# Transposing wo on VectorE and by DMA instead of on TensorE, in a conditional-attention kernel

**Trace summary.** How to read it: one execution, slowest core, us unless ns; L and a number is a source line. 1 busy time by engine, 2 the same in 40 slices (tenths; PEclk the granted TensorE clock), 3 DMA queues, 4 the chain that set the end, 5 groups by cost and what they waited for, 6 DMA issues and landing times.

```text
span 443.6 us, 13487 instructions
## 1 busy us (share of the span) xinstructions
PE 435.1 (98%) x5876; PEld 349.7 (79%) x5876; DVE 282.9 (64%) x354; ACT 129.5 (29%) x207; POOL 129.9 (29%) x80
## 2 busy tenths in 40 slices
PE   7899999999999999999999999999999999999997
PEld 6787776888878888788887888788887788888876
DVE  2739995588537865378635885468844686457742
ACT  2327353134132331324113340313413232123300
POOL 3103450165003630056200670017500463015600
PEclk9999999999999999999999999999999999999999
DMA  6964422433233332414324241243320313200242
GB/s 188 313 184 104 110 47 52 105 79 93 84 85 67 94 117 72 100 41 105 106 50 103 61 114 72 49 108 88 105 79 20 80 39 98 74 3 1 73 121 95
DMA packets 40059, 39.70 MB, mean 89 GB/s; under 512 B 9042, under 2 KB 25794, under 8 KB 40002
## 3 DMA queue, kind: packets, MB, share of 16 engines
q1 hardware_dynamic: 39106, 37.90, 32.4%
q10 hardware_dynamic: 672, 0.84, 0.7%
q0 software_dynamic: 224, 0.12, 0.1%
HBM read 13.66 MB, written 8.39 MB: 50 GB/s over the span
## 4 chain that ended last, share of the span: by engine, by line
PE 91%; DVE 3%; POOL 1%; ACT 1%; DMA 1%; ACTq 1%; issue 1%; DVEq 0%
PE work L811 54%; PE work L852 19%; PE score L894 5%; PE av L911 5%; PE score L774 3%; PE av L811 2%; DMA w_sb<-in_L_cond_weights_dram 1%; POOL prob L339 1%; PE work L824 1%; ACT x L372 1%; DVE rowmax L584 1%; DVE turned_x L552 1%; DVE prob L577 1%; POOL prob L334 0%; DVE wvT_l L525 0%
## 5 line engine op out<-in xcount | busy, mean ns | idle before, releaser
L334 POOL TENSOR_TENSOR prob<-prob,rowmax 128x1024 f32<-128x1024 f32 x32 | 61.4, 1920 | 249.2 <-DVE rowmax L584 249.2
L339 POOL TENSOR_TENSOR prob<-prob,rowinv 128x1024 f32<-128x1024 f32 x32 | 62.9, 1965 | 28.6 <-DVE rowinv L590 28.5
L588 DVE TENSOR_REDUCE rowsum<-prob 128x16 f32<-128x1024 f32 x32 | 39.0, 1218 | 22.6 <-ACT prob L418 22.6
L811 PE MATMUL work<-wvT_h,x1T_l 128*128 128x512 f32 x124 | 49.3, 398 | 0.2 <-DVE wvT_l L525 0.2
L577 DVE TENSOR_TENSOR prob<-score,mask 128x1024 f32<-128x1024 f32 x32 | 38.6, 1210 | 16.4 <-PE score L894 16.4
L372 ACT ACTIVATE KT<-work 128x512 f32<-128x512 f32 x30 | 17.9, 598 | 104.6 <-PE work L811 104.0
L811 PE MATMUL work<-wvT_h,x1T_h 128*128 128x512 f32 x124 | 48.4, 390 | 0.0
L811 PE MATMUL work<-wvT_l,x1T_h 128*128 128x512 f32 x124 | 48.3, 390 | 0.0
L811 PE MATMUL work<-x1T_h,wqT_l 128*128 128x512 f32 x116 | 47.5, 410 | 0.3 <-DVE x1T_l L557 0.3
L811 PE MATMUL work<-x1T_h,wkT_l 128*128 128x512 f32 x120 | 47.0, 392 | 0.0
L811 PE MATMUL work<-x1T_l,wkT_h 128*128 128x512 f32 x120 | 46.7, 389 | 0.0
(11 more groups left out here) (124 smaller groups left out, 679.4 us busy)
## 6 DMA issues: line engine op xcount, KB each, us to landing
probT<-probT SPq DMA_DIRECT2D x64, 128.0 KB, 2.3
out_dram<-x SPq DMA_DIRECT2D x31, 256.0 KB, 2.0
x_sb<-in_x_dram SPq DMA_DIRECT2D x30, 256.0 KB, 4.5
x1T<-turned_x SPq DMA_DIRECT2D x112, 64.0 KB
prob<-in_L_cond_Wk_dram SPq DMA_DIRECT2D x2, 512.0 KB, 7.2
x<-in_L_cond_Wv_dram SPq DMA_DIRECT2D x1, 1024.0 KB, 7.2
x<-in_L_cond_Wo_dram SPq DMA_DIRECT2D x1, 1024.0 KB, 6.2
attnT_h<-V SPq DMA_DIRECT2D x16, 64.0 KB, 2.6
```

The lines of the kernel that those rows point to most:

```text
L334: nc.gpsimd.tensor_tensor(prob[:, c], prob[:, c], broadcast(rowmax, c), ALU.subtract).then_inc(shifted, 1)
L339: nc.gpsimd.tensor_tensor(prob[:, c], prob[:, c], broadcast(rowinv, c), ALU.mult).then_inc(normed, 1)
L588: nc.vector.reduce_sum(rowsum[:, c, :], prob[:, c], AX_X).then_inc(summed, 1)
L811: last = nc.tensor.matmul(bank, left[a](c), right[b](c), start=(n == 0), stop=(n == 3 * C - 1))
```

**Old kernel.**

| what | value |
|---|---|
| median of 3 runs | 444.94 us (444.45 to 445.54) |
| the profiled execution: its time, its span | 445.32 us, 443.6 us |
| PE busy | 435.1 us (98%) |
| DVE, ACT, POOL busy | 282.9, 129.5, 129.9 us |
| mean of one ACT copy KT<-work, 128 x 512 | 598 ns |
| granted TensorE clock | 1.00 of full speed |

**Computes.**

```python
def _L0_cond_ref(x, conditions, weights):
    w = weights[conditions]
    return jnp.einsum('bct,bcd->bdt', x, w)

def _L1_cond_ref(hidden_states, attention_precision, Wq, Wk, Wv, Wo):
    b, s, _ = hidden_states.shape
    def proj(x, W):
        y = jnp.einsum('bsd,ed->bse', x, W)
        return y.reshape(b, s, NHEAD, HEAD_DIM).transpose(0, 2, 1, 3)
    q = proj(hidden_states, Wq)
    k = proj(hidden_states, Wk)
    v = proj(hidden_states, Wv)
    beta = jnp.minimum(attention_precision, 4.0)[:, None]
    q = q * beta
    scores = jnp.einsum('bhqd,bhkd->bhqk', q, k) / np.sqrt(HEAD_DIM)
    causal = jnp.tril(jnp.ones((s, s), dtype=bool))
    scores = jnp.where(causal, scores, jnp.finfo(scores.dtype).min)
    attn = jax.nn.softmax(scores, axis=-1)
    out = jnp.einsum('bhqk,bhkd->bhqd', attn, v)
    out = out.transpose(0, 2, 1, 3).reshape(b, s, D_MODEL)
    return jnp.einsum('bsd,ed->bse', out, Wo)

x = x + _L0_cond_ref(x, itok_B_1_198, L0_cond_weights)       # x: 64 x 64 x 512, weights 200 x 64 x 64
x = x + _L1_cond_ref(x, cond_1[:, None, :], Wq, Wk, Wv, Wo)  # 512 x 512 each, 16 heads of 32
```

**Patch.** wo's transposes on TensorE are gone. VectorE turns wo in 32 x 32 blocks into probT, SyncE moves the blocks into the third x1 buffer after those of wv and before those of x1, and the split into high and low halves is done in the second group. The conditional weights of the second group are all loaded by GpSimd, and the third group's loads are issued behind x1's moves. GpSimd clears probT only after wo's blocks have left it. probT's first moves of the first group are issued by ScalarE, which also copies V's last tile in place of VectorE. v0 waits for wv's low half chunk by chunk. The loops over groups on ScalarE and VectorE are unrolled. Left out below are renamed helpers (turned_high, turned_low and turn_weight do for wo, too, what wv_hi, wv_lo and turn_wv did), semaphores and the unrolled loops.

```diff
@@ -34,15 +34,13 @@
 
 
     FIRST = {"wq0": 0, "wq1": 1, "q0": 0, "wk0": 3, "q1": 2, "wk1": 1, "k0": 0, "wq2": 3, "k1": 2, "wq3": 1, "q2": 0,
-             "wk2": 3, "q3": 2, "wk3": 1, "k2": 0, "k3": 2, "wo0": 3, "v0": 0, "wo1": 1, "v1": 2, "wo2": 3, "v2": 0,
-             "wo3": 2, "v3": 1}
+             "wk2": 3, "q3": 2, "wk3": 1, "k2": 0, "k3": 2, "v0": 0, "v1": 1, "v2": 0, "v3": 1}
     STEADY = {f: n % 2 for n, f in enumerate("q0 k0 q1 k1 q2 k2 q3 k3 v0 v1 v2 v3 o0 o1 o2 o3".split())}
     BANKS = 4
 
     HIGHS = [f for f in FIRST if f[0] == "w"]
 
     W0_SP, W0_ACT, W0_POOL = (2, 4), (0, 1, 6), (3, 5, 7)
-    W1_SP, W1_POOL = (0, 1, 2, 3), (4, 5, 6, 7)
 
     class Section:
 
...
@@ -201,9 +199,30 @@
                              cond_w[bass.ds(s, 1)].rearrange("o c d -> (o c) d")).then_inc(loaded, 16)
 
 
+
         turned_wv = V[:].rearrange("q p d -> q (p d)").rearrange("q (j c b) -> q j c b", c=C, b=B32)
 
-        moved_wv = attnT_h[:].bitcast(F32)
+        turned_wo = probT[:].rearrange("q c h k -> q (c h k)")[:, 0:C * D].rearrange("q (j c b) -> q j c b", c=C, b=B32)
+        turned_w = {"wv": turned_wv, "wo": turned_wo}
+        moved_w = {"wv": attnT_h[:].bitcast(F32), "wo": gens[2][:, :, :]}
+
+        def move_turned(engine, to, turned, moved):
+
+            for k in range(R):
+                for i in range(R):
+                    engine.dma_start(to[k * B32:(k + 1) * B32, :, i * P:(i + 1) * P],
+                                     turned[i * B32:(i + 1) * B32, k:R * C:R, :, :].rearrange("q c p b -> q c (p b)")
+                                     ).then_inc(moved, 16)
+
+        def move_prob_on(engine):
+            for b2 in range(2):
+                q0, q1 = b2 * HALF, b2 * HALF + B32
+                engine.dma_start(probT[q0:q0 + B32, :, 2, :], probT[q1:q1 + B32, :, 1, :]).then_inc(probT_moved, 16)
+                engine.dma_start(probT[q0:q0 + B32, :, 0, :], probT[q0:q0 + B32, :, 1, :]).then_inc(probT_moved, 16)
+
+        def move_weight(engine, k):
+            engine.wait_ge(w_turned[k], C)
+            move_turned(engine, moved_w[k], turned_w[k], w_moved[k])
 
         block = ctx.enter_context(nc.Block())
 
@@ -220,30 +239,15 @@
                 for b in batches:
                     load_one_w(sp, g, b, loaded[b])
 
-            def move_turned(to, turned, moved, features=range(R)):
-
-                for k in features:
-                    for i in range(R):
-                        sp.dma_start(to[k * B32:(k + 1) * B32, :, i * P:(i + 1) * P],
-                                     turned[i * B32:(i + 1) * B32, k:R * C:R, :, :].rearrange("q c p b -> q c (p b)")
-                                     ).then_inc(moved, 16)
-
-            def move_x1T(g, features=range(R)):
+            def move_x1T(g):
                 sp.wait_ge(x1_turned, g * PAIRS).then_inc(moving, 1)
                 if not (isinstance(g, int) and g == 1):
                     sp.wait_ge(x1T_low, g * C)
-                move_turned(x1T, turned_x1, x1T_moved, features)
-
-            def move_wv():
-                sp.wait_ge(wv_turned, C)
-                move_turned(moved_wv, turned_wv, wv_moved)
+                move_turned(sp, x1T, turned_x1, x1T_moved)
 
             def move_prob(g, n):
                 sp.wait_ge(turned, g * C + 2 * n + 2)
-                for b2 in range(2):
-                    q0, q1 = b2 * HALF, b2 * HALF + B32
-                    sp.dma_start(probT[q0:q0 + B32, :, 2, :], probT[q1:q1 + B32, :, 1, :]).then_inc(probT_moved, 16)
-                    sp.dma_start(probT[q0:q0 + B32, :, 0, :], probT[q0:q0 + B32, :, 1, :]).then_inc(probT_moved, 16)
+                move_prob_on(sp)
 
             def store(sec, g, gen, p):
                 sp.wait_ge(emptied[sec.bank(f"o{p}")], sec.filled(f"o{p}")).then_inc(storing, 1)
@@ -266,18 +270,15 @@
                 g = sec.g
                 if sec.first:
                     sp.wait_ge(layer_full, 2)
+                    sp.dma_start(raw["wo"], w_chunks["wo"]).then_inc(raw_loaded["wo"], 16)
                     load_x(1)
-                    load_w(1, W1_SP, [w_loaded] * GB)
-                    sp.dma_start(raw["wo"], w_chunks["wo"]).then_inc(raw_loaded["wo"], 16)
-                    move_wv()
+                    move_weight(sp, "wv")
+                    move_weight(sp, "wo")
+                    move_x1T(1)
 
                     sp.wait_ge(layer_full, 4)
                     load_x(2)
-                    load_w(2, range(1), [w_loaded] * GB)
-                    move_x1T(1, range(R - 1))
-                    move_prob(0, 0)
-                    move_x1T(1, range(R - 1, R))
-                    load_w(2, range(1, GB), [w_loaded] * GB)
+                    load_w(2, range(GB), [w_loaded] * GB)
                     return
                 move_prob(g - 1, 1)
                 if g + 2 < G:
...
@@ -324,8 +324,6 @@
             nc.gpsimd.affine_select(out=tri[:, :], in_=tri[:, :], compare_op=ALU.is_ge, fill=MASKED, base=0,
                                     pattern=[[-1, P]], channel_multiplier=1).then_inc(tri_ready, 1)
 
-            nc.gpsimd.memset(probT[:, :, 0, :], 0.0).then_inc(probT_zero, 1)
-
             def broadcast(t, c):
                 return t[:, c, :].unsqueeze(2).to_broadcast([P, SLOTS, S])
 
@@ -343,11 +341,15 @@
                 for c in range(0, C, 2):
                     shift(g, c)
                     shift(g, c + 1)
+                    if isinstance(g, int) and g == 0 and c == 0:
+
+                        pool.wait_ge(w_moved["wo"], 16 * R * R)
+                        nc.gpsimd.memset(probT[:, :, 0, :], 0.0).then_inc(probT_zero, 1)
                     normalise(g, c)
                     normalise(g, c + 1)
 
             pool.wait_ge(layer_full, 2)
-            for b in W1_POOL:
+            for b in range(GB):
                 load_one_w(pool, 1, b, w1_loaded[b])
             section(0)
             with pool.Fori(1, G - 1) as g:
...
@@ -394,11 +396,8 @@
                     act.wait_ge(y_moved, (g - GENS + 1) * (16 * PAIRS) + 16)
                 copy(gens[gen][:, p, :], score[:, p, :]).then_inc(x1_copied, 1)
 
-            def x1T_hi(g, c, after=None):
+            def x1T_hi(g, c):
                 if c == 0:
-                    if after is not None:
-
-                        act.wait_ge(full[after.bank("v3")], after.filled("v3"))
                     act.wait_ge(x1T_moved, g * (16 * R * R))
                 copy(x1T_h[:, c, :].rearrange("q (p i b) -> q i p b", p=PAIRS, b=B32),
                      x1T[:, c, :].rearrange("q (i p b) -> q i p b", p=PAIRS, b=B32)).then_inc(x1T_high, 1)
@@ -432,7 +431,7 @@
                 weight_high(sec, "wq", 3)
                 weight_high(sec, "wk", 2)
                 for c in range(C):
-                    wv_hi(c)
+                    turned_high("wv", c)
                 for p in range(PAIRS):
                     x1_copy(1, 1, p)
                 weight_high(sec, "wk", 3)
@@ -440,27 +439,34 @@
                 k_copy(sec, 2)
                 exp(0, 1)
                 k_copy(sec, 3)
-                weight_high(sec, "wo", 0)
                 v_copy(sec, 0)
-                weight_high(sec, "wo", 1)
+
+                act.wait_ge(probT_zero, 1)
+                act.wait_ge(turned, 2)
+                move_prob_on(act)
                 v_copy(sec, 1)
-                weight_high(sec, "wo", 2)
+                v_copy(sec, 2)
                 exp(0, 2)
-                v_copy(sec, 2)
-                weight_high(sec, "wo", 3)
+                v_copy(sec, 3)
+                for c in range(C):
+                    x1T_hi(1, c)
                 exp(0, 3)
-                for c in range(C):
-                    x1T_hi(1, c, section_first)
 
             def section(sec, gen):
                 g = sec.g
                 attn_hi(g - 1, 0)
                 attn_hi(g - 1, 1)
                 k_copy(sec, 0)
+                if g == 1:
+                    for c in range(C):
+                        turned_high("wo", c)
                 k_copy(sec, 1)
                 attn_hi(g - 1, 2)
                 attn_hi(g - 1, 3)
                 if not sec.last:
+                    if g == 1:
+
+                        act.wait_ge(w_low["wo"], C)
                     for p in range(PAIRS):
                         x1_copy(g + 1, (gen + 1) % GENS, p)
                 k_copy(sec, 2)
...
@@ -537,9 +541,10 @@
 
             def add_eye(g):
                 if isinstance(g, int) and g == 1:
-                    for b in W1_POOL:
+                    for b in range(GB):
                         dve.wait_ge(w1_loaded[b], 16)
-                dve.wait_ge(w_loaded, g * (16 * GB) - 16 * len(W1_POOL))
+                else:
+                    dve.wait_ge(w_loaded, (g - 1) * (16 * GB))
                 nc.vector.tensor_tensor(w_sb[:].rearrange("q a m d -> q (a m) d"),
                                         w_sb[:].rearrange("q a m d -> q (a m) d"),
```

(76 more changed lines are left out.)

**Effect.** About level: a run takes 0.42% more time than it did.

The changed kernel takes 447.49 us (median of 20 runs, 443.81 to 450.96), the kernel before 445.45 us (20 runs, 444.45 to 447.22): ratio 1.0042, 95% interval [1.0023, 1.006].

What follows compares the result with a forecast made beforehand. TensorE was taken to bound the kernel, busy for 435.1 of 443.6 us. A saving of 1.8 us less two added waits of 0.2 us gave a 1.4 us gain: 443.5 us, range 442.3 to 445.1.

Steps and rivals of the forecast that it cites:

- The saving: First group: four rounds of wo transposes, 1.4 us, and waits on wvT_l and woT_l, 0.2 us each, go; 1.8 us.
- The step that failed first: First group: probT's memset waits for wo's moves, to about 45.5 us, so the normalising slips by up to 1 us.
- The second step that failed: SyncE's queue: wo's sixteen moves take 10.3 us, x1's end near 54 us, still ahead of their use near 58.
- v3's wait for its bank: First group: ScalarE holds v1's copy behind probT's moves, so v3 may wait 0 to 0.6 us.
- The wait for x1T's low half: First group's end: ScalarE copies v3 before rounding x1T, so the present 0.3 us wait grows to about 0.5.
- The base: Whole kernel: the time before the change, 444.94 us, from which the gain of 1.4 us was taken.
- The strongest counter-case: First group: late probT moves block ScalarE by 3 us or more, about 446.5 us; slower by over 0.3%: chance 0.11.

**Why the prediction was wrong.**

- **Outcome and main cause.** 443.5 us was predicted, in a range of 442.3 to 445.1 us, with a chance of 0.11 for slower. It is slower, 447.49 against 445.45 us. The main cause is new idle time of TensorE, and the granted clock that falls after it in 12 of 20 runs: at the start, because the clearing of probT was taken from there, and at the end of the first group and in the second, because SyncE's queue got wo's sixteen moves. Two remedies each turn the sign: with the idle time at the start filled by six matmuls the kernel takes 444.88 us (ratio to the kernel before 0.9985 [0.9972, 0.9997]), with eight of wo's moves issued by GpSimd instead of SyncE 443.95 us (0.997 [0.995, 0.9989]). With the same eight moves on GpSimd and the clearing back at the start it takes 443.54 us (0.9946 [0.9919, 0.9972]); with the clearing put back alone it is only level with the kernel before, 445.72 us (1.0018 [0.9988, 1.0048]). The clock is not all of it: the eight runs of the changed kernel at full clock have a median of 446.03 us, no faster than before, since waits use up what the change saves.

- **The saving was right where it is made.** The prediction took four rounds of wo transposes at 0.35 us and two waits of 0.2 us out of TensorE's stream, 1.8 us, of which 1.6 us fall before the last V projection of the first group, v3. With the first clearing of probT put back at its old place, v3 was ready to start at 54.40 us instead of 56.48 us, a saving of 2.08 us. But waits behind it use it up. Even in the fastest kernel, at 443.54 us, the second group's attention starts at 72.84 us, against 72.64 us before, though its start lost only 0.36 us (first q product at 15.28 instead of 14.92 us). Its lead of 1.7 us in the profiles (spans of 441.9 and 443.6 us) comes later: the third group's first layer takes 1.88 us instead of 3.09 us, and a stop of 0.64 us near the end is gone, both without a wait that the profile shows. The prediction had no such term.

- **The step that failed first: the clearing was costed only where it was put, not where it was taken from.** The prediction said that the memset behind wo's moves would delay the normalising by up to 1 us, and took the start as unchanged. But the old memset, from 7.08 to 8.02 us, had held VectorE's 64 x 64 copy of the mask (0.91 us instead of 0.19 us), and so the first layer. Without it the first layer starts at 7.96 us instead of 8.67 us, while its second half's weights come no earlier (11.29 us in this profile, 10.73 us in that of the kernel before); TensorE idles 1.81 us instead of 0.55 us, and in the profiled run the granted clock falls to 0.50 (1.2 GHz) and is back at 1.00 (2.4 GHz) at 22 us. The q product of the second feature chunk then starts at 23.28 us instead of 18.66 us. Six matmuls in that idle time whose result nobody reads, and nothing else, bring the kernel from 447.49 to 444.88 us, all 12 runs at a clock of 0.999 or 1.00. That the clock follows what TensorE has just done is also what the Trainium skill says ("TensorE: Matmul & The Clock Gate", Part 1, The HAM clock gate: the default state is throttled, and activity releases it); the trace agrees, with 1.81 us idle before the fall to 0.50. For the copy held by GpSimd the Trainium skill has a reason ("SBUF — State Buffer", SBUF: two separate sides: GpSimd and VectorE, in a two-port mode, share a port pair that the one that starts first holds for a whole instruction); the trace agrees with 0.91 against 0.19 us, but no run here shows in which mode the copy ran.

- **The second step that failed: SyncE's queue.** The prediction worked out that x1's moves would end near 54 us and stopped there. Behind them in the queue stand the third group's loads and the second half of probT's moves, on which the second group's attention waits; that wait was put at nothing. In the profiled run sixteen moves of wo took 12.23 us instead of the 10.3 us forecast, the queue was full from 26.9 to 77.3 us, and the attention waited 1.3 us for probT. There was little slack to begin with: in the kernel before the last of these moves is issued at 70.00 us and takes 2.3 us to land (the median of such moves), so TensorE, which comes to them at 72.64 us, is by this estimate only 0.3 us behind them. A stream that is 1.8 us shorter must wait there unless these moves come earlier, too. The run with wo's blocks in a tile of their own and the clearing back at the start shows it: v3's wait shrinks to 0.31 us, and the time is 447.54 us, with a wait of 2.9 us for probT and a clock of 0.50 behind it. Taking eight moves off the queue as well as putting the clearing back gave 443.54 us; taking off the eight moves alone gave 443.95 us.

- **Two waits were named and sized too small.** v3's wait for its bank, because ScalarE holds v1's copy behind probT's moves, was put at 0 to 0.6 us and measured 1.77 us. The wait for x1T's low half, with ScalarE copying V's last tile first, was put at 0.5 us and measured 1.53 us.

- **The sum by the profiled run.** At the q product of the second feature chunk the changed kernel is 4.62 us later than the kernel before, at v3 4.07 us (2.3 us won on the way, 1.77 us lost to the wait there), at the second group's first product 5.12 us, at its attention 6.49 us, after the third group's first layer 5.26 us and at the end 4.6 us. In such a run, with a low clock, the start is the largest loss.

- **The sum by the medians.** With the eight moves on GpSimd and the clearing back, the kernel is 445.44 - 443.54 = 1.9 us faster than before. The start costs 2.6 us with the queue as changed if it is mended by filling (447.49 - 444.88), 1.8 us if by the clearing (447.49 - 445.72), and 0.4 us with half of the moves on GpSimd (443.95 - 443.54); the queue accordingly costs 1.3 us (444.88 - 443.54), 2.2 us (445.72 - 443.54) or 3.5 us (447.49 - 443.95). These are medians of runs of which a part has a low clock: with the eight moves on GpSimd alone the clock was 0.992 in four of 12 runs, and those took 445.97 to 447.54 us. So both causes are shown, and their shares are not settled; the runs are of more than one chip, too, and the times for the kernel before differ by 0.2 us.

- **The base was low.** The 1.4 us of gain were taken from 444.94 us, the median of three runs; 20 runs gave 445.45 us. This moved the forecast by 0.5 us, and explains nothing of the sign.

- **The strongest counter-case was of the right kind and in the wrong size.** It had ScalarE blocked by 3 us behind probT's moves, for 446.5 us. ScalarE was blocked, but that cost TensorE a wait of 1.77 us, and with that wait at 0.31 us the time didn't fall.

- **Left open.** Taking the early clearing away from the kernel before, without the rest of the change, cost 0.8 us in the median (446.21 us, ratio 1.0016 [0.9992, 1.004]) and lowered the clock in three of 12 runs, against 12 of 20 in the changed kernel and three of 31 in the kernel before. With the clearing put back in the changed kernel six of 12 runs still had a low clock; where it fell in them isn't shown. Why the second half's weights are ready at 10.6 us in some profiles and at 11.3 us in others, and why the kernel before stops for 1.2 us in the third group's first layer and for 0.64 us near the end, isn't shown either.

**What to carry to other kernels.**

Before an instruction is moved, look at what it delays where it stands: a memset that holds up the engine beside it may be what keeps TensorE from outrunning its data. Before a stream is shortened, look how close behind the next wait it already runs: here an estimated 0.3 us of slack stood against a saving of 2 us. A wait on TensorE has two prices, its length and what the granted clock does after it; where a wait can't be taken away, it can be filled with matmuls whose result nobody reads, which was worth 2.6 us here (447.49 to 444.88 us). A queue is costed to its last entry that something waits for, not to the entry that was added; when one issuing engine's queue is full, moves can go to another; here that was worth 3.5 us (447.49 to 443.95 us). The Trainium skill advises it, too ("Perfetto Trace Analysis", DMA Optimizations: where issuing is the limit, balancing over the engines that can issue DMAs may help).

**What the runs showed of the hardware.**

- Waits of 1.66 and 1.81 us at the start, where TensorE had been idle in part before, were followed by a granted clock of 0.50, and so was one of 2.94 us in the second group, between long runs of matmuls. A wait of 2.07 us before v3, also between long runs of matmuls, was not. The length of a wait alone does not tell whether the clock falls.
- A 64 x 64 copy on VectorE took 0.91 us beside a 0.94 us clearing by GpSimd, and 0.19 us alone.
- GpSimd issued eight of wo's moves in 4.37 us (0.55 us each); SyncE's sixteen took 11.2 to 12.2 us (0.70 to 0.76 us each on average): 0.60 us for most, 1.5 to 1.7 us for one or two of each sixteen.
